# A bidirectional Mamba-2 layer with an FP6 feed-forward: time steps projected with standing weights, tail on centred rows, idle products, new step orders

## The chip, the cores and the metric

The kernel runs on the 8 NeuronCores of one Trainium2 chip, each with a part of the work and with no exchange between them. The metric is the device time of the slowest core in microseconds (us), as the median of several runs.

## What is computed

The input x is 2 rows of 2048 tokens with 256 channels. With d = one of two directions (forward, and the same on the reversed sequence with its own convolution, dt bias, A, D and norm weights):

```python
x = x + sum over d of mamba2_d(layernorm(x))
x = x + ffn(layernorm(x))

def mamba2(x):                              # D_INNER 512, D_STATE 128, 8 heads of 64
    z, xBC, dt = split(x @ W_in.T)          # 512, 768 and 8 columns
    xBC = silu(causal_conv4(xBC))           # 4 taps for each channel
    xs, B, C = split(xBC)                   # 512, 128, 128
    dt = softplus(dt + dt_bias); A = -exp(A_log)
    y = ssd(xs * dt, dt * A, B, C) + D * xs # state scan in chunks of 128 tokens
    y = y * silu(z)
    return (y * rsqrt(mean(y*y) + EPS) * norm_w) @ W_out.T

def ffn(x):                                 # blocks of 32 channels: scale = max|block| / 7.5,
    return q(x) @ q(weight).T + bias        # values / scale rounded to the FP6 e2m3 grid, times scale
```

## The kernel before, in words

**Tiling.** A row of 2048 tokens is cut into 4 segments (`PARTS`) of 512 tokens (`SEG`), and a core owns one of them (`OWN`). For the other three, the light ones, it computes only what it needs of them: the projections, convolutions and time steps that give the state which enters its own segment in either direction. The own segment has 4 chunks of 128 tokens; both directions make 8 chunk steps n = 0 to 7.

**Stages.** (1) SyncE's queue loads one segment after another, between them the weights in cuts (`W_CUTS`) and the constants `cb`. (2) Tokens are normalised (DVE `statistics` L868, POOL `group_rstd` L1381 and `normalise` L1387, with DVE's `group_shift` L879 between), transposed on PE (`turn_xn` L600), and split into a high and a low fp32r part by ACT (`take_hi` L1199) and DVE (`take_lo` L891). (3) `project_x` (L574, six products 128x512 for each of the 21 channel blocks, 5 for each light segment and 6 for the own) writes one of four PSUM banks; ACT copies it (`take_x` L1226) and puts the centre tap into the bank (`center` L1252), DVE adds two or three taps (`tap1`, `tap2`, `tap0`, all L983), POOL adds the fourth of some blocks (`tap0_add` L1425) from what ACT scaled (`tap0_mul` L1266). The bank is free when DVE's last tap has read it. (4) `project_dt` (L637, L639) makes the time steps, DVE sums them (`take_dt` L899) and applies the softplus in 15 small steps (`soften`). `project_z` has the form of `project_x` and feeds `take_z` (L1230). (5) PE's `cumulate` (L658 to L664) makes running sums of dt*A, ACT their exponentials (`exp_coef` L1242), and then come the light states (`turn_lx` L690, DVE `weigh` L1012, `light_state` L699). (6) For each chunk step n: `front_x` and `front_e` (L733 to L741) on PE, ACT's two exponentials (`decays` L1307), DVE's `make_m`, then `from_state`, `to_state`, `diag_t`, `diag_m` (L775), DVE's `decayed_yo` and `make_y`, POOL's `gate` (L1445), ACT's `square` (L1313), POOL's `rms_mean` and `rms_pow`. (7) The tail, for each of 4 chunks i: `make_u` (DVE L1064), `turn_u` (PE L789), `take_uT` (ACT L1324), `out_proj` (PE L798), then DVE's `x2_sum` (residual, L1072), `x2_stats`, `x2_aggr`, POOL's `tail_var` (L1468) and `tail_pow` (L1480), DVE's `round_norm` (L1088) and the quantisation (`round_amax` L1094 to `round_sub` L1133), POOL's `dequant_mul` (L1485), `turn_qd` (PE L805), `take_xdT` (ACT L1329), `ffn` (PE L813), `tail_out` (DVE L1139) and the store.

**What sets the order.** Each engine runs a list of step names written out by hand (`ORDER`); the n-th time a name stands there it runs for the n-th item. An engine does its list strictly in order, and a step waits on semaphores at its head, so everything behind a waiting step on that engine waits too. PE's `take(bank, ...)` waits until the previous user of a bank has been read. At the start PE issues `WARM_UPS` = 22 products of zeros.

```python
def project_dt(g):                          # before: the tokens stand, the 16 weight columns move
    for t in range(Q):
        for kk in range(KD):
            pe.matmul(dt_bank[:, at:at + 2 * HEADS], xnh[:, g % 2, kk, cols], wdt[:, kk, :], ...)
            pe.matmul(dt_bank[:, at:at + HEADS], xnl[:, g % 2, kk, cols], wdt[:, kk, 0:HEADS], ...)
```

## Time and profile before

| what | us |
|---|---|
| median of 3 runs (lowest, highest) | 162.35 (161.97, 162.75) |
| profiled execution, its own time | 162.32 |
| its span, first to last instruction, slowest core (core 5) | 159.8 |
| spans of the other seven cores | 156.4 to 158.4 |
| busy on core 5: PE, DVE, ACT, POOL | 142.3, 124.1, 104.6, 98.5 |

A span is what the profiler sees between a core's first and last instruction; the execution's own time holds 2.5 us more. Times in the views are us from the start of the span of the core named. The granted clock is given as a share of TensorE's full 2.4 GHz, so 0.50 is 1.2 GHz.

### The profile page before, as it was taken

What the parts mean: (1) busy time and instruction counts of PE and PEld (TensorE: products, weight loads), DVE (VectorE), ACT (ScalarE), POOL (GpSimd) and SP (SyncE); (2) the same over time, 40 slices, a digit from 0 to 9 for tenths busy, and PEclk for the clock granted to TensorE, in tenths of its full rate; (3) what the DMA queues carried; (4) which work ended last, traced back from release to release, by engine and by line L of the source; (5) the groups of instructions that cost most, each with busy time, mean ns of one, the idle gap of its engine ahead of it and who ended that gap; (6) DMA issues with size and microseconds to landing.
All of it is one profiled execution on the core that took longest, in us unless ns stands there. A gap on an engine that the chain in (4) does not pass through costs nothing.

```text
span 159.8 us, 2704 instructions; the slowest of 8 cores (156.4 to 159.8 us)
## 1 busy us (share of the span) xinstructions
PE 142.3 (89%) x808; PEld 106.1 (66%) x808; DVE 124.1 (78%) x268; ACT 104.6 (66%) x165; POOL 98.5 (62%) x125
## 2 busy tenths in 40 slices
PE   7957499999999979999999999999999999984473
PEld 2335378989887747865656677876976778962341
DVE  1445738999999999939387999997566798499962
ACT  3064927999999999997979972489984522410010
POOL 1664986899754100189353669797897975765251
PEclk9999659999999999999999999999999999999879
DMA  5899920000000000000000000000000000000011
GB/s 141 180 277 314 348 121 4 2 0 2 2 0 0 4 2 0 0 0 0 0 4 0 0 4 0 2 0 4 2 0 0 0 4 0 0 2 0 2 63 68
DMA packets 3262, 6.21 MB, mean 39 GB/s; under 512 B 560, under 2 KB 1840, under 8 KB 3248
## 3 DMA queue, kind: packets, MB, share of 16 engines
q1 hardware_dynamic: 3248, 6.04, 12.5%
q8 instruction: 6, 0.10, 0.2%
q14 instruction: 8, 0.07, 0.1%
HBM read 5.52 MB, written 0.52 MB: 38 GB/s over the span
## 4 chain that ended last, share of the span: by engine, by line
PE 73%; issue 10%; DVE 6%; POOL 6%; ACT 4%; DVEq 0%; POOLq 0%; ACTq 0%
PE bank L574 19%; PE bank L775 9%; PE bank L699 7%; PE bank L827 5%; PE bank L751 4%; PE bank L759 3%; PE bank L600 3%; PE bank L767 2%; PE bank L690 2%; PE bank L738 2%; PE bank L724 2%; PE bank L639 2%; PE bank L741 2%; PE bank L733 2%; PE bank L637 2%
## 5 line engine op out<-in xcount | busy, mean ns | idle before, releaser
L574 PE MATMUL bank<-xnh,wih 128*128 128x512 f32 x42 | 18.8, 448 | 3.7 <-DVE xnl L891 2.0
L1425 POOL TENSOR_TENSOR space_o<-space_o,tap 128x512 f32<-128x512 f32 x11 | 14.5, 1331 | 7.6 <-DVE space_o L983 4.2
L574 PE MATMUL bank<-xnh,wil 128*128 128x512 f32 x42 | 17.3, 412 | 0.0
L574 PE MATMUL bank<-xnl,wih 128*128 128x512 f32 x42 | 17.3, 411 | 0.0
L775 PEld LDWEIGHTS bank<-space_x,space_a 128*128 128x128 f32 x128 | 15.3, 192 | 2.6 <-issue 2.3
L1252 ACT ACTIVATE bank<-bank,cb 128x512 f32<-128x512 f32 x21 | 15.7, 753 | 0.2
L775 PE MATMUL bank<-space_x,space_a 128*128 128x64 f32 x128 | 15.2, 272 | 0.0
L1012 DVE TENSOR_TENSOR space_x<-bank,wl 128x512 f32<-128x512 f32 x12 | 8.2, 689 | 6.9 <-PE bank L699 6.3
L983 DVE SCALAR_TENSOR_TENSOR bank<-space_a,cb,bank 128x512 f32<-128x512 f32 x18 | 13.1, 747 | 0.5 <-ACT bank L1252 0.5
L574 PEld LDWEIGHTS bank<-xnh,wih 128*128 128x128 f32 x42 | 8.5, 202 | 6.5 <-issue 3.0
L1307 ACT ACTIVATE space_a<-bank 128x512 f32<-128x512 f32 x16 | 9.0, 593 | 5.7 <-PE bank L741 5.6
L1425 POOL TENSOR_TENSOR space_b<-space_b,tap 128x512 f32<-128x512 f32 x8 | 10.3, 1294 | 3.8 <-ACT tap L1266 3.8
L699 PE MATMUL bank<-space_x,btl 128*128 128x512 f32 x24 | 11.6, 599 | 0.2 <-DVE st L1020 0.2
L1226 ACT ACTIVATE space_a<-bank 128x512 f32<-128x512 f32 x15 | 8.9, 604 | 4.0 <-PE bank L574 3.9
L1445 POOL TENSOR_TENSOR space_a<-space_a,sz 128x512 f32<-128x512 f32 x8 | 10.6, 1330 | 0.2
L983 DVE SCALAR_TENSOR_TENSOR space_o<-rawo,cb,space_o 128x512 f32<-128x512 f32 x15 | 10.8, 765 | 0.0
L1313 ACT ACTIVATE space_n<-space_a 128x512 f32<-128x512 f32 x8 | 5.0, 626 | 8.7 <-POOL space_a L1445 8.7
L1037 DVE SCALAR_TENSOR_TENSOR space_a<-space_a,bank 128x1024 f32<-128x1024 f32 x8 | 9.7, 1210 | 0.0
L574 PEld LDWEIGHTS bank<-xnl,wih 128*128 128x128 f32 x42 | 8.3, 198 | 2.1
L574 PEld LDWEIGHTS bank<-xnh,wil 128*128 128x128 f32 x42 | 8.5, 202 | 1.3
L1401 POOL CAST pc<-cs 128x64 bf16<-128x64 f32 x1 | 0.2, 237 | 14.7 <-DVE cs L967 14.7
L827 PE MATMUL bank<-tap 128*128 128x512 bf16 x22 | 7.9, 542 | 1.2 <-DVE tap L1169 1.2
(204 smaller groups left out, 419.6 us busy)
## 6 DMA issues: line engine op xcount, KB each, us to landing
space_x<-x_light SPq DMA_DIRECT2D x2, 512.0 KB, 9.2
space_o<-w_in_t SPq DMA_DIRECT2D x2, 384.0 KB, 6.5
cb<-cblock SPq DMA_DIRECT2D x1, 640.0 KB, 10.5
space_x<-x_light SPq DMA_DIRECT2D x2, 256.0 KB, 3.2
space_o<-w_in_t SPq DMA_DIRECT2D x1, 512.0 KB, 8.9
xo<-x_own SPq DMA_DIRECT2D x1, 512.0 KB, 10.8
wo<-w_out_t SPq DMA_DIRECT2D x1, 512.0 KB, 9.6
out<-space_a SPq DMA_DIRECT2D x4, 128.0 KB, 1.8
```

Source lines behind the costliest of these rows:

```text
L574: done = pe.matmul(place, left[a](kk), right[b](kk), start=(at == 0), stop=(at == len(pairs) - 1))
L699: pe.matmul(state_bank[:], btl[:, s % 2, t, :], xd[:, i % 2, :], start=(t == 0), stop=(t == Q - 1)).then_inc(light_done, 1)
L775: last = pe.matmul(yd_bank[:, h * HD:(h + 1) * HD], ee[:, n % 2, h * P:(h + 1) * P], xd[:, n % 2, h * HD:(h + 1) * HD], start=False, stop= ...
L827: pe.matmul(wide_bank[:], zeros[:, 0:P], zeros, start=True, stop=True)
L983: v.scalar_tensor_tensor(sum_out(k, which), raw_of(k, shift_of(k, which)), tap_weight(k, which), sum_in(k), ALU.mult, ALU.add).then_inc(do ...
L1012: v.tensor_tensor(heads(xd[:, i % 2, :]), heads(x_bank(i)[:]), over_heads(wl[:, i * HEADS:(i + 1) * HEADS]), ALU.mult).then_inc(lx_taken, 1)
L1037: v.scalar_tensor_tensor(heads(ee[:, n % 2, :], P), heads(ee[:, n % 2, :], P), 1.0, g_bank[:, cols].unsqueeze(1).to_broadcast([P, HEADS, P ...
L1226: a.activation(to, proj_bank(k)[:], ACT.Copy).then_inc(x_taken, 1)
L1252: a.activation(proj_bank(k)[:], proj_bank(k)[:], ACT.Identity, scale=tap_weight(k, PAD), bias=c("conv_b", k, 1)).then_inc(act_center_made, 1)
L1307: a.activation(ee[:, n % 2, half * DI:(half + 1) * DI], e_bank(half)[:], ACT.Exp).then_inc(e_taken, 1)
L1425: g_.tensor_tensor(conv_of(k), conv_of(k), tap[:, i % 2, :], ALU.add).then_inc(pool_conv_done, 1)
L1445: g_.tensor_tensor(yy[:, n % 2, :], yy[:, n % 2, :], sz[:, chunk(n), :], ALU.mult).then_inc(gated, 1)
```

## The change

1. **Time steps.** `project_dt` lets the weights stand and 512 tokens move: 4 products 128x512 for each segment where there were 16 small ones. `wdt` grows from 16 to 224 columns, zero but for 16 of them, and a shifted window of it places each segment's results in rows 32g to 32g+15 of one bank. The result has channels on partitions, so ACT copies it (`take_dtT`) and PE transposes it (`turn_dt`, 4 transposes). POOL clears `wdt` among its first fills, and ACT's `weight_high` waits for that.
2. **Tail.** `own_rows` puts the residual into a bank of its own (banks 2 and 3) by a product with the identity and `out_proj` adds to it; DVE's `x2_sum` goes, statistics and `round_mean` read the bank. `round_mean` subtracts the mean alone, so it no longer waits for POOL's `tail_pow`; the reciprocal deviation is multiplied into the block scales (`round_back`, 8 columns) that dequantise. ACT's `take_x2` copies the sum out for the bias. The last chunk is dequantised on DVE (`dequant_last`) and not on POOL.
3. **Idle products.** `keep_warm`: 3 products of zeros, 6 times (5 at the start, one between the `ffn` steps), from a tile `idle` of their own.
4. **Orders.** All four lists are new.

```diff
     "tensor": """
-        turn_xn turn_xn project_x project_x turn_xn project_x turn_xn project_x project_x project_x project_dt
+        keep_warm turn_xn turn_xn keep_warm keep_warm project_x project_x project_x project_x turn_xn
+        keep_warm turn_xn keep_warm project_x project_x project_x project_dt turn_xn turn_xn project_x
...
+            def keep_warm(i):
+
+                after_holder(wide_bank)
+                for _ in range(3):
+                    pe.matmul(wide_bank[:], zeros[:, 0:P], zeros, start=True, stop=True)
+
...
+                lo = DT_AT - g * DT_ROWS
+                pairs = [(kk, one) for one in (xnh, xnl) for kk in range(KD)]
+                for at, (kk, one) in enumerate(pairs):
+                    last = pe.matmul(dt_bank[:], wdt[:, kk, lo:lo + P], one[:, g % 2, kk, :],
+                                     start=(g == 0 and at == 0), stop=(g == PARTS - 1 and at == len(pairs) - 1),
+                                     skip_group_check=True)
+                last.then_inc(dt_projected, 1)
+
+            def turn_dt(i):
+                pe.wait_ge(dt_copied, 1)
+                take(dt_bank, dt_summed, 1)
                 for t in range(Q):
...
+            def own_rows(i):
+
+                pe.wait_ge(own_loaded, 16)
+                take(sum_bank(i), x2_summed, i + 1)
+                pe.matmul(sum_bank(i)[:, 0:DM], ident, xo[:, chunk(Q + i), :], start=True, stop=False, skip_group_check=True)
+
...
-            def round_norm(i):
-                dve.wait_ge(trs_made, i + 1)
+            def round_mean(i):
+
+                dve.wait_ge(mean2_made, i + 1)
                 need(dve, qx_made, i - 1)
-                v.tensor_scalar(xn2[:, i % 2, :], x2[:, i % 2, :], tmv[:, i % 2, 0:1], trs[:, i % 2, :],
-                                ALU.subtract, ALU.mult).then_inc(xn2_made, 1)
+                v.tensor_scalar(xn2[:, i % 2, :], sum_bank(i)[:, 0:DM], tmv[:, i % 2, 0:1], None,
+                                ALU.subtract).then_inc(xn2_made, 1)
...
+            def round_back(i):
+
+                dve.wait_ge(trs_made, i + 1)
+                dve.wait_ge(rinv_made, i + 1)
                 need(dve, dequantised, i - 1)
...
+                v.tensor_scalar(back[:, i % 2, :], scl[:, i % 2, :], trs[:, i % 2, :], None, ALU.mult).then_inc(back_scaled, 1)
...
+            def take_dtT(i):
+                act.wait_ge(dt_projected, PARTS)
+                a.activation(dtT, dt_bank[:], ACT.Copy).then_inc(dt_copied, 1)
...
+            def take_x2(i):
+
+                act.wait_ge(xn2_made, i + 1)
+                need(act, x2_biased, i - 1)
+                a.activation(x2[:, i % 2, :], sum_bank(i)[:, 0:DM], ACT.Copy).then_inc(x2_summed, 1)
+
...
+                g_.memset(wdt[:].bitcast(F32), 0.0).then_inc(wdt_cleared, 1)
```

**PE, where segment 1 arrives.** L574 (L594 after) is `project_x`, L600 (L620 after) `turn_xn` on segment 1, L587 `keep_warm`. Before, two channel blocks of segment 0 stand ahead of this place:

```order
L574 MATMUL bank<-xnh,wih 128x512
L574 MATMUL bank<-xnh,wil 128x512
L574 MATMUL bank<-xnl,wih 128x512
L600 MATMUL bank<-cb,space_x 128x128 x4
L574 MATMUL bank<-xnh,wih 128x512
L574 MATMUL bank<-xnh,wil 128x512
L574 MATMUL bank<-xnl,wih 128x512
```

And now, with four blocks ahead of it:

```order
L594 MATMUL bank<-xnh,wih 128x512
L594 MATMUL bank<-xnh,wil 128x512
L594 MATMUL bank<-xnl,wih 128x512
L620 MATMUL bank<-cb,space_x 128x128 x4
L587 MATMUL bank<-idle 128x512 x3
L620 MATMUL bank<-cb,space_x 128x128 x4
L587 MATMUL bank<-idle 128x512 x3
L594 MATMUL bank<-xnh,wih 128x512
L594 MATMUL bank<-xnh,wil 128x512
L594 MATMUL bank<-xnl,wih 128x512
```

Blocks 2 and 3 of segment 0 moved ahead of the first transposes of segment 1, and idle products stand behind each pair of transposes.

**ACT, around the exponentials of the running sums.** L1226 (L1271 after) is `take_x`, L1252 (L1301) `center`, L1230 (L1279) `take_z`, L1242 (L1291) `exp_coef`. Before:

```order
L1226 ACTIVATE rawo<-bank 128x512
L1252 ACTIVATE bank<-bank,cb 128x512
L1226 ACTIVATE rawo<-bank 128x512
L1230 ACTIVATE sz<-bank 128x512
L1242 ACT_TABLE_LOAD
L1242 ACTIVATE coef<-bank 128x288
L1230 ACT_TABLE_LOAD
L1230 ACTIVATE sz<-bank 128x512 x2
L1266 ACTIVATE tap<-space_a,cb 128x512
```

And now:

```order
L1271 ACTIVATE rawo<-bank 128x512
L1301 ACTIVATE bank<-bank,cb 128x512
L1271 ACTIVATE rawo<-bank 128x512
L1301 ACTIVATE bank<-bank,cb 128x512
L1279 ACTIVATE sz<-bank 128x512 x2
L1291 ACT_TABLE_LOAD
L1291 ACTIVATE coef<-bank 128x288
L1279 ACT_TABLE_LOAD
L1279 ACTIVATE sz<-bank 128x512 x2
L1315 ACTIVATE tap<-space_a,cb 128x512
```

The centre tap of the last channel block (C of the own segment) and the second `take_z` moved ahead of `exp_coef`, and the fourth `take_z` up behind the third.

**DVE, at the start of the tail.** Before (L1056 `make_y`, L1072 `x2_sum`, L1077 `x2_stats`, L1088 `round_norm`):

```order
L1051 TENSOR_TENSOR space_a<-bank,coef 128x512
L1064 SCALAR_TENSOR_TENSOR space_b<-space_a,rr,cb 128x512
L1072 TENSOR_TENSOR space_b<-bank,xo 128x256
L1056 TENSOR_TENSOR space_a<-bank,space_a 128x512
L1077 BN_STATS tst<-space_b 128x6
L1083 BN_AGGR tmv<-tst 128x2
L1088 TENSOR_SCALAR space_b<-space_b,tmv,trs 128x256
L1094 TENSOR_REDUCE amax<-space_b 128x8
```

And now (L1106 `x2_stats`, L1118 `round_mean`, L1091 `make_y`, L1099 `make_u`):

```order
L1091 TENSOR_TENSOR space_a<-bank,space_a 128x512
L1099 SCALAR_TENSOR_TENSOR space_b<-space_a,rr,cb 128x512
L1106 BN_STATS tst<-bank 128x6
L1112 BN_AGGR tmv<-tst 128x2
L1118 TENSOR_SCALAR space_b<-bank,tmv 128x256
L1124 TENSOR_REDUCE amax<-space_b 128x8
L1086 TENSOR_TENSOR space_a<-bank,coef 128x512
L1129 TENSOR_SCALAR scl<-amax 128x8
L1141 RECIPROCAL rinv<-scl 128x8
L1146 TENSOR_TENSOR space_b<-space_b,rinv 128x256
L1099 SCALAR_TENSOR_TENSOR space_b<-space_a,rr,cb 128x512
L1091 TENSOR_TENSOR space_a<-bank,space_a 128x512
```

`x2_sum` is gone, and chunk 0 of the tail is quantised up to the division (L1146) ahead of the last `make_y`.

## Rows read from the trace of the kernel before

**Rows 1.** all cores, from first to last instruction

```profile
core 0: 156.7 us, clock 0.967
...
core 5: 159.8 us, clock 0.968
```

**Rows 2.** core 5 by stretch: length, busy PE, PEld, DVE, ACT, POOL, clock, DMA

```profile
28.00:60.00 32.00, 30.00 (x179) 25.32 (x180) 31.97 (x79) 31.13 (x52) 18.75 (x21) 1.00 0.01 2
...
84.00:136.00 52.00, 51.98 (x367) 39.27 (x367) 43.99 (x60) 34.35 (x55) 39.93 (x43) 1.00 0.01 1
```

**Rows 3.** chain that ended last, core 5, start: us, length, what

```profile
12.47 3.05 PE bank L574 x12
15.52 2.84 issue
18.36 1.09 PE bank L600 x4
19.45 2.56 PE bank L574 x6
```

**Rows 4.** stretch 16 to 24 us of core 5, same columns as rows 2

```profile
16.00:24.00 8.00, 5.64 (x18) 4.70 (x19) 4.16 (x7) 4.88 (x10) 6.93 (x9) 0.59 0.63 233
```

**Rows 5.** core 0: first transposes of segment 1; L775 durations, first, last start

```profile
17.66 0.63 PE L600 MATMUL bank<-cb,space_x 128*128 128x128 f32 x4 [1.30 <-issue]
...
L775 PE MATMUL bank<-space_x,space_a x128: 219/275/275, 91.8 to 132.8; 128*128 128x64 f32 x128
```

**Rows 6.** core 5: L775, last chunk products

```profile
L775 PE MATMUL bank<-space_x,space_a x128: 219/275/275, 95.0 to 135.9; 128*128 128x64 f32 x128
```

**Rows 7.** timeline of core 5, PE: time steps of segment 0 and what follows

```profile
27.60 0.17 PE L637 MATMUL bank<-wdt,xnh 128*128 128x16 f32 x1
...
29.30 0.48 PE L574 MATMUL bank<-xnh,wih 128*128 128x512 f32 x1
```

**Rows 8.** timeline of core 5, start, length: around the running sums

```profile
65.18 0.43 PE L658 MATMUL bank<-asb,cb 128*128 128x96 f32 x2
65.36 0.60 ACT L1230 ACTIVATE sz<-bank 128x512 f32<-128x512 f32 x1
...
65.97 1.28 ACT L1242 ACT_TABLE_LOAD   x1
...
67.27 0.41 ACT L1242 ACTIVATE coef<-bank 128x288 f32<-128x288 f32 x1
...
70.56 0.67 PE L699 MATMUL bank<-space_x,btl 128*128 128x512 f32 x1
```

**Rows 9.** timeline of core 5, DVE and POOL in the tail

```profile
139.30 0.41 DVE L1088 TENSOR_SCALAR space_b<-space_b,tmv,trs 128x256 f32<-128x256 f32 x1 [1.82 <-POOL trs L1480]
...
145.70 0.42 DVE L1072 TENSOR_TENSOR space_b<-bank,xo 128x256 f32<-128x256 f32 x1
...
152.66 0.42 DVE L1133 TENSOR_TENSOR space_a<-space_a 128x256 f32<-128x256 f32 x1
153.00 0.42 DVE L1129 TENSOR_TENSOR space_a<-space_a 128x256 f32<-128x256 f32 x1
...
154.25 0.62 POOL L1485 TENSOR_TENSOR space_a<-space_a,scl 128x256 f32<-128x256 f32 x1 [0.36 <-DVE space_a L1133]
...
157.12 0.43 DVE L1139 TENSOR_TENSOR space_a<-bank,space_a 128x256 f32<-128x256 f32 x1 [0.44 <-PE bank L813]
```

**Rows 10.** groups by form: count, busy us, mean ns, idle before

```profile
L1307 ACT ACTIVATE space_a<-bank 128x512 f32<-128x512 f32 x16 | 9.0, 593 | 5.7 <-PE bank L741 5.6
...
L798 PE MATMUL bank<-wo,space_a 128*128 128x256 f32 x32 | 7.5, 384 | 0.8 <-ACT space_a L1324 0.8
...
L1088 DVE TENSOR_SCALAR space_b<-space_b,tmv,trs 128x256 f32<-128x256 f32 x4 | 1.6, 398 | 1.9 <-POOL trs L1480 1.8
...
L1120 DVE TENSOR_SCALAR space_a<-space_a 128x256 f32<-128x256 f32 x4 | 1.1, 280 | 0.0
```

**Rows 11.** timeline of core 5, POOL: low part of the z weights

```profile
20.53 2.38 POOL L1355 TENSOR_TENSOR wil<-space_o,wih 128x1024 fp32r<-128x1024 f32 x1
```

190 lines of the change are left out of this document (102 added, 88 removed).

## The prediction

> **What bounds the kernel now.** I read the cores first [rows 1]: core 5 sets the span, 3.1 us above core 0. The same work stands 3.1 us later on it at the end of the chunk steps too: the last product of L775 starts at 132.8 on core 0 [rows 5] and at 135.9 on core 5 [rows 6]. So the delay arises early and nothing later gives it back. The chain shows where [rows 3]. PE ends two channel blocks at about 15.5, stands idle 2.84 us until segment 1 is normalised, and starts its transposes at 18.36, only 0.7 us after core 0 [rows 5]. The granted clock then lies at half, 1.2 GHz, for most of 16 to 24 us (mean 0.59) [rows 4]: a block of six products takes 2.56 us where two took 3.05 before. The remaining 2.4 us of the 3.1 are this. Core 0's mean clock is as low (0.967 against 0.968 [rows 1]), so it has a half clock too, but in a place where it costs no time.
>
> The busy times by stretch say what limits the rest [rows 2]. From 28 to 60 us DVE is busy 31.97 of 32 us, ACT 31.13, PE 30.0: three engines are full, and PE, the least of them, has 2 us of waits. From 84 to 136 us PE is busy 51.98 of 52, the others have room. In the tail DVE is the queue: from the last residual sum at 145.70 its instructions follow at 0.34 us (256 columns) until POOL's last dequantisation at 154.25, and the last output is added at 157.12 to 157.55 [rows 9].
>
> The sum goes against the profiled execution, 162.32 with a span of 159.8; the median of the runs is 162.35, the same within 0.03. About 0.5% of the time, 0.8 us, is what a measurement of this kernel can tell from no change.
>
> **Part 1, the start: -2.4 us.** Blocks 2 and 3 of segment 0 (2 x 1.4 to 1.5 us by rows 3) move into the 2.84 us of idle, and idle products fill what is left, so PE never stands for as long as it did ahead of the fall. I take the half clock to go on core 5, which leaves it the 0.7 us by which its segment comes later. The 15 idle products of the start stand in waits: at most the first three lie on the path, behind the 22 warm-ups, and there ACT's `take_hi` and segment 1 are later than they. Against it stands one wait: `constants` on DVE moved ahead of `group_shift` of segment 1 and waits for ACT's `exp_alog`, which needs block 1. By the start of block 0 at 12.47 and 3.05 us for two blocks that is about 17.5 with DVE's five small steps, against 16.9 now; the transposes come at about 19.0, which is when blocks 2 and 3 end. Bounds: nothing gained (the clock falls all the same) and -3.1 (all of the distance to core 0).
>
> **Part 2, the time steps: 0.** They took 1.70 us of PE for each segment [rows 7]. The new form is 4 products of 512 columns; at L574's pace (3.05 us for 12) that is 1.0 us. 4 x 0.7 less 0.44 for `turn_dt` (4 transposes, like four of L600) saves 2.4 us of PE. But it falls where PE has 2 us of waits already and DVE and ACT are full [rows 2], so what PE saves becomes waiting for a bank. ACT gets one copy more (0.5 to 0.6 us, the form of `take_z` [rows 8]). I cost the pair at 0 here and put ACT's share into part 3. POOL's clearing of `wdt` is over long before the first weights land. Bounds: -2.4 (all shows) and +0.6 (ACT's copy alone shows).
>
> **Part 3, the new orders up to the chunk steps: -0.6 us.** The exponentials of the sums start at 67.27, `cumulate` at 65.18, the first light state at 70.56; between, PE does two blocks of z [rows 8]. ACT runs without a gap up to 67.27. Ahead of `exp_coef` ACT now has the copy (0.5), one centre tap (0.7) and one `take_z` (0.5) more and one `tap0_mul` (0.6) less, and it has done 0.4 more when segment 1 is in: +0.7 us, against 0.9 us of idle in 28 to 60 us [rows 2]. That is even. DVE's five small constants (0.7 us) leave its full stretch, two taps (1.3) enter it, three steps are done earlier: even too, as DVE waits for ACT's centre taps. So `cumulate` comes when core 0's does, less nothing, and I charge 0.4 us for POOL, which now has the low part of the z weights (2.38 us [rows 11]) ahead of its work for segment 2. What PE gains is one block of z (1.4 us) moved ahead of `cumulate` into its waits; `own_rows` for chunk 0 costs a quarter of `out_proj`, 0.43. -1.4 + 0.43 + 0.4 = -0.6. Bounds: -2.0 and +1.5 (a wait of one ACT step for each of two light states).
>
> **Part 4, the tail: -2.1 us.** From `x2_sum` of the last chunk to the last subtraction DVE has 29 instructions: 18 of 256 columns at 0.34, 6 short ones at 0.21, 5 of 8 columns at 0.12, in sum 8.0; the rows show 8.55 with the hand-over [rows 9]. Now chunk 0 and most of chunk 1 are quantised earlier, because `round_mean` doesn't wait for POOL, as `round_norm` does for 1.82 us [rows 9]. From the last `x2_stats` on there are 13 x 0.34, 4 x 0.21, 7 x 0.12 and 0.42 for `dequant_last`: 6.5 us. I take the last `out_proj` to end when it does now, because two things cancel: POOL reaches the last reciprocal root 1 us earlier (two tail steps left its way), and DVE reaches the last `make_y` 0.9 us later behind chunk 0's steps. DVE gets to the last `x2_stats` about 0.6 us after it could. So the last dequantised rows stand at 145.7 + 0.6 + 6.5 = 152.8, against 154.87 now: -2.1. Behind them transposes, copy, product, output and store stay; ACT's copies for the bias lie beside the transposes. The other three `own_rows` fill waits of `take_uT`. Bounds: -1.0 (the chain of dependent steps shows, 1 us more) and -3.5.
>
> `round_mean` now reads its rows from PSUM. The rows show `round_norm`, from SBUF, at 398 ns, and `x2_sum`, from PSUM, at 0.42 us; only `round_magic` with two constants takes 280 ns [rows 9, 10]. I take 0.42, no loss. The Trainium skill, "VectorE: DVE Perf Modes", section "Why PSUM operands drop a tier", says that fp32 from PSUM runs at the single rate, where one fp32 source in SBUF may run at the double rate. By that rule the move would cost 4 x 0.13 us on DVE, and the sum would be 0.5 us less of a gain; the trace disagrees for this form, since from SBUF it had no double rate to lose.
>
> **Sum.** -2.4 + 0 - 0.6 - 2.1 = -5.1 us. 162.3 - 5.1 = **157.2 us**.
>
> **The rivals.**
> - **The clock falls all the same.** For: POOL now makes the low dt weights and normalises segment 2 behind more of its own work, which by my estimate from rows 11 leaves PE some 1.6 us idle at 25 to 28 us, with no idle products there; and a fall cost core 5 2.4 us. Against: on core 5 the clock fell after 2.84 us of standing still [rows 3, 4], and no such stretch is left. Part 1 is lost: 159.6.
> - **What PE saves shows.** If ACT and DVE were only as full as the lock-step through four banks makes them, the 2.4 us of part 2 come off, and the new orders with them: 157.2 - 2.4 - 0.4 = 154.4. For: PE has just 2 us of waits in 32. Against: DVE is at 31.97 of 32.
> - **Slower: PE waits at `front_e` in the chunk steps.** The third `front_e` now stands before the second `diag_t`, so both its banks need ACT's second pair of exponentials, which stands behind two `tap0_mul`; PE's queue holds all else behind it. Price: a pair is 2 x 0.59 us [rows 10]; if six of the eight steps wait for a whole pair, +7.1: 164.3. It decides from 5.9 us of waits on, where PE has 0.02 of them now [rows 2]. Against: ACT is busy 34.35 of 52 us there.
> - **It doesn't do what it says:** the early gains turn into waits and the tail's chain of dependent steps takes its own back: 162.0.
>
> **How the numbers follow.** The sum as worked out 0.58; all PE work shows 0.17 (154.4); the clock falls 0.12 (159.6); nothing 0.05; slower 0.08. Faster by over 0.5% are the first three, 0.87; within 0.5% is the fourth, 0.05; slower by over 0.5% the last, 0.08. The range takes in 154.4 and 159.6 with 1 us of unknown costs on either side: 153.5 to 160.7. Outside it are the last two cases and the ends of the first.
>
> **What would show it.** In the profile after: a granted clock of 1.00 from 12 to 28 us on every core, and spans of the cores within about 1 us of each other; the distance between core 0 and core 5 at the last chunk product 0.7 us and not 3.1; time steps in groups of four 512-column products; PE with more idle than 2 us in the conv stretch, ended by DVE; the first light state about 3 us earlier on core 5 and 0 to 1 us on core 0; chunk steps with PE still full; no wait of DVE for POOL's root between the first statistics and the first maximum; and 2 us less from the last chunk product to the last output. The prediction is wrong if core 0's chunk steps end over 2 us earlier or later than now less 0.6, if a half clock stands on the slowest core ahead of the tail, or if the tail is shorter by less than 1 or more than 3.5 us.

## The result and the profile after

The changed kernel takes 159.91 us (median of 4, 158.94 to 160.31) against 162.16 us; the ratio is 0.988 [0.983, 0.993]. The forecast was 157.2: faster, as said, and inside the range, but 2.2 us were gained and not 5.1 (1.9 by the ratio). Ratios are of the executions in the chip's faster state alone and medians are of all executions, so that e10 below has a median of 162.87 us and a ratio that goes with 161.2. The profiled execution took 158.94, the shortest of the four, 1.7 us more than its longest span. The view of all cores:

```profile
core 0: 157.2 us, clock 1.000
core 1: 156.4 us, clock 1.000
core 2: 156.1 us, clock 1.000
...
core 5: 157.1 us, clock 1.000
```

Core 5 lost 2.7 us of span, but core 0 is 0.5 us longer than in [rows 1]. In the other three executions one or two cores show a mean clock of 0.989, and one of them is the longest core each time, with 157.9 to 158.5 us; the cores at full clock have 156.9 in the mean. So the profile shows an execution without a fall of the clock, while the median stands among those with one. The stretches of core 5 that answer to [rows 2, 4] (same columns):

```profile
16.00:24.00 8.00, 7.14 (x35) 4.99 (x34) 7.37 (x23) 7.93 (x15) 6.35 (x7) 1.00 0.68 227
28.00:60.00 32.00, 29.32 (x141) 21.94 (x140) 31.86 (x71) 30.79 (x48) 18.08 (x19) 1.00 0.01 1
84.00:136.00 52.00, 52.00 (x367) 39.76 (x366) 44.85 (x66) 33.31 (x57) 41.02 (x45) 1.00 0.00 1
```

In this execution the clock no longer falls in 16 to 24 us, the conv stretch is as full as it was, and PE is still full in the chunk steps. The chunk products (L775 became L800), first of core 0, then of core 5, with their first and last start:

```profile
L800 PE MATMUL bank<-space_x,space_a x128: 219/275/323, 92.2 to 134.6; 128*128 128x64 f32 x128
L800 PE MATMUL bank<-space_x,space_a x128: 219/275/323, 92.1 to 134.5; 128*128 128x64 f32 x128
```

Core 5 gained 1.4 us here; core 0 came **1.8 us later** than in [rows 5], where it was to come 0.6 earlier. The moment differs from core to core, so the mean of the eight tells more: it went from 133.4 us to 134.1. Core 0 around the running sums, timeline, each row with start and length:

```profile
63.54 0.49 DVE L997 TENSOR_TENSOR later<-later,asb 128x24 f32<-128x24 f32 x2
64.13 0.43 PE L683 MATMUL bank<-asb,cb 128*128 128x96 f32 x2
64.31 0.60 ACT L1279 ACTIVATE sz<-bank 128x512 f32<-128x512 f32 x1 [0.22 <-PE bank L594]
66.37 0.41 ACT L1291 ACTIVATE coef<-bank 128x288 f32<-128x288 f32 x1 [0.17 <-DVE cs L1002]
69.20 1.02 PE L724 MATMUL bank<-space_x,btl 128*128 128x512 f32 x2
```

The last of the sums is late on DVE, so `cumulate` starts at 64.13 (before, on this core: 62.03), and all behind it moves. On each of the eight cores the way from the last `turn_xn` to `cumulate` is 24.6 to 24.7 us, and was 23.0. The tail of core 5, DVE's timeline and then the end of the chain of waits:

```profile
131.79 0.43 DVE L1106 BATCH_NORM_STATS2 tst<-bank 128x6 f32<-128x256 f32 x1 [0.43 <-PE bank L828]
132.48 0.48 DVE L1118 TENSOR_SCALAR space_b<-bank,tmv 128x256 f32<-128x256 f32 x1
133.00 0.42 DVE L1124 TENSOR_REDUCE amax<-space_b 128x8 f32<-128x256 f32 x1
...
135.85 0.68 DVE L1091 TENSOR_TENSOR space_a<-bank,space_a 128x512 f32<-128x512 f32 x1
...
145.28 0.41 DVE L1106 BATCH_NORM_STATS2 tst<-bank 128x6 f32<-128x256 f32 x1
```

```profile
151.85 0.34 DVE space_a L1176
152.24 0.44 PE bank L839 x2
152.68 1.74 PE bank L847 x8
154.44 0.42 DVE space_a L1183
```

The 1.82 us that DVE waited for POOL's root [rows 9] are gone. From the last chunk product to the last `tail_out` it is 19.9 us now and was 21.2.

Half of that wait comes back in another form. Two instructions of the tail, `make_u` (L1099) and `round_magic` (L1157), are longer than their like, and `round_magic` runs beside POOL's `gate` (L1501). The last row is POOL's `gate` in the kernel before, on the same core:

```profile
134.71 1.22 DVE L1099 SCALAR_TENSOR_TENSOR space_b<-space_a,rr,cb 128x512 f32<-128x512 f32 x1
136.60 1.27 POOL L1501 TENSOR_TENSOR space_a<-space_a,sz 128x512 f32<-128x512 f32 x1 [1.23 <-DVE space_a L1091]
136.76 1.27 DVE L1157 TENSOR_SCALAR space_a<-space_a 128x256 f32<-128x256 f32 x1
```

```profile
137.00 1.27 POOL L1445 TENSOR_TENSOR space_a<-space_a,sz 128x512 f32<-128x512 f32 x1
```

The other three `round_magic` take 0.24 to 0.29 us. Before, this `gate` lay for the most part in DVE's 1.82 us of waiting and no `round_magic` was over 0.30 us. One of 1.26 to 1.27 us stands on all eight cores of every kernel here with the order of after's tail, and in none of those with before's. That `gate` is what holds it is read from their lying side by side; no run moved `gate` alone.

### The profile page after: what moved, and what is told of

It is laid out like the page before. It is cut to its first block, busy times and chain, and to the rows that moved or that the text cites. A ratio compares the mean times of both kernels' runs of the same rounds, so it can differ in the third digit from the quotient of the medians.

```text
span 157.2 us, 2687 instructions; the slowest of 8 cores (156.1 to 157.2 us)
## 1 busy us (share of the span) xinstructions
PE 142.5 (91%) x788; PEld 101.6 (65%) x790; DVE 127.1 (81%) x269; ACT 107.0 (68%) x170; POOL 99.3 (63%) x125
## 4 chain that ended last, share of the span: by engine, by line
PE 44%; DVE 15%; issue 5%; ACT 1%; DVEq 0%; ACTq 0%
PE bank L800 8%; PE bank L724 7%; PE bank L776 4%; PE bank L784 3%; PE bank L594 3%; PE bank L763 2%; PE bank L749 2%; PE bank L766 2%; PE bank L758 2%; PE bank L792 2%; PE bank L715 2%; DVE bank L1018 2%; DVE space_b L1099 1%; PE bank L828 1%; PE bank L740 1%
## 5 line engine op out<-in xcount | busy, mean ns | idle before, releaser
L594 PE MATMUL bank<-xnh,wih 128*128 128x512 f32 x42 | 17.8, 424 | 2.6 <-DVE space_o L1018 1.3
L594 PE MATMUL bank<-xnl,wih 128*128 128x512 f32 x42 | 16.6, 395 | 0.0
L594 PE MATMUL bank<-xnh,wil 128*128 128x512 f32 x42 | 16.6, 395 | 0.0
L1301 ACT ACTIVATE bank<-bank,cb 128x512 f32<-128x512 f32 x21 | 15.7, 755 | 0.4
L800 PEld LDWEIGHTS bank<-space_x,space_a 128*128 128x128 f32 x128 | 15.2, 192 | 1.1 <-issue 0.9
L800 PE MATMUL bank<-space_x,space_a 128*128 128x64 f32 x128 | 15.3, 272 | 0.0
L594 PEld LDWEIGHTS bank<-xnh,wih 128*128 128x128 f32 x42 | 7.9, 188 | 7.1 <-issue 5.6
L1501 POOL TENSOR_TENSOR space_a<-space_a,sz 128x512 f32<-128x512 f32 x8 | 11.1, 1383 | 1.7 <-DVE space_a L1091 1.6
L1018 DVE SCALAR_TENSOR_TENSOR space_o<-rawo,cb,space_o 128x512 f32<-128x512 f32 x15 | 11.3, 788 | 0.1
L1271 ACT ACTIVATE space_a<-bank 128x512 f32<-128x512 f32 x15 | 8.9, 596 | 2.9 <-PE bank L594 2.9
L1072 DVE SCALAR_TENSOR_TENSOR space_a<-space_a,bank 128x1024 f32<-128x1024 f32 x8 | 9.7, 1211 | 0.3 <-ACT space_a L1356 0.2
L594 PEld LDWEIGHTS bank<-xnl,wih 128*128 128x128 f32 x42 | 7.9, 188 | 1.9
L1443 POOL TENSOR_SCALAR space_x<-space_x,rstd,shift 128x256 f32<-128x256 f32 x12 | 6.5, 560 | 4.0 <-DVE shift L914 4.0
L1315 ACT ACTIVATE tap<-space_a,cb 128x512 f32<-128x512 f32 x12 | 8.6, 718 | 0.3 <-POOL space_o L1481 0.3
L594 PEld LDWEIGHTS bank<-xnh,wil 128*128 128x128 f32 x42 | 7.9, 189 | 1.3
```

What stands on the lines that cost most here:

```text
L594: done = pe.matmul(place, left[a](kk), right[b](kk), start=(at == 0), stop=(at == len(pairs) - 1))
L800: last = pe.matmul(yd_bank[:, h * HD:(h + 1) * HD], ee[:, n % 2, h * P:(h + 1) * P], xd[:, n % 2, h * HD:(h + 1) * HD], start=False, stop= ...
L1018: v.scalar_tensor_tensor(sum_out(k, which), raw_of(k, shift_of(k, which)), tap_weight(k, which), sum_in(k), ALU.mult, ALU.add).then_inc(do ...
L1072: v.scalar_tensor_tensor(heads(ee[:, n % 2, :], P), heads(ee[:, n % 2, :], P), 1.0, g_bank[:, cols].unsqueeze(1).to_broadcast([P, HEADS, P ...
L1271: a.activation(to, proj_bank(k)[:], ACT.Copy).then_inc(x_taken, 1)
L1301: a.activation(proj_bank(k)[:], proj_bank(k)[:], ACT.Identity, scale=tap_weight(k, PAD), bias=c("conv_b", k, 1)).then_inc(act_center_made, 1)
```

## Experiments

All were timed beside the kernel before on the same chip; the ratio is to it. The stations below are last or first starts on core 0 (from the views of single lines), at full clock from 16 us to the last chunk product in each. The first column differs by a microsecond between executions of one kernel (in after again, e15, it is 38.4 on core 0), the distances between the next four by 0.1 to 0.2 us.

| kernel | last turn_xn | cumulate | first light state | last chunk product | last make_y | last tail_out |
|---|---|---|---|---|---|---|
| before | 39.0 | 62.0 | 67.4 | 132.8 | 133.1 | 154.1 |
| after | 39.5 | 64.1 | 69.2 | 134.6 | 136.0 | 154.6 |
| e3 | 40.6 | 65.7 | 70.8 | 136.2 | 137.5 | 156.1 |
| e5 | 38.5 | 64.5 | 70.1 | 136.8 | 138.1 | 156.7 |
| e7 | 38.8 | 61.8 | 67.2 | 132.6 | 132.9 | 154.5 |
| e10 | 38.9 | 62.5 | 70.1 | 135.6 | 137.0 | 155.6 |
| e11 | 39.2 | 62.2 | 67.5 | 133.4 | 136.0 | 154.6 |
| e12 | 38.9 | 64.6 | 70.0 | 135.9 | 138.4 | 157.0 |
| e13 | 39.4 | 62.4 | 67.7 | 133.7 | 135.0 | 153.6 |
| e14 | 38.4 | 64.3 | 69.6 | 135.6 | 136.9 | 155.5 |

### The idle products and the start: e1, e2, e6, e7

**e1**, after without any idle product:

```diff
-        keep_warm turn_xn turn_xn keep_warm keep_warm project_x project_x project_x project_x turn_xn
-        keep_warm turn_xn keep_warm project_x ...
+        turn_xn turn_xn project_x project_x project_x project_x turn_xn turn_xn project_x ...
```

> After with the six keep_warm steps taken out, nothing else. Theory A (the products hold the clock at the start): the granted clock falls to about 0.6 in 16 to 24 us on at least one core, that core's last chunk product comes some 2 to 3 us later than the others', and the kernel takes 161.5 to 162.5 us. Theory B (four projection blocks ahead of the third turn hold it by themselves): clock 1.00 on every core and 159.9 us, or 0.1 to 0.3 less since nothing waits behind an idle product.

162.93 us, ratio 1.012 [1.006, 1.019], 3 us over after. Core 1 by stretch (length, busy PE, clock, DMA):

```profile
12.00:16.00 4.00, 2.50 (x8) 0.56 0.98 304
16.00:20.00 4.00, 4.00 (x12) 0.59 1.01 341
```

PE's blocks run at half clock, up to 15 us on core 4, up to 19 on core 1, and a fall is there on all eight cores. Theory A stands and B falls; A undercounted, since it looked for one slow core and left out the tail. This edit takes the last three idle products away too, and from the last chunk product to the last output it is 21.1 to 21.6 us on the eight cores, not 19.9 to 20.0. At the last chunk product the loss is 2.1 us in the mean of the cores.

**e2**, before with only the idle products and their tile:

```diff
-        turn_xn turn_xn project_x project_x turn_xn project_x turn_xn project_x ...
+        keep_warm turn_xn turn_xn keep_warm keep_warm project_x project_x turn_xn project_x keep_warm
+        turn_xn keep_warm project_x ...
```

> Before with the six keep_warm steps at the same places and their own tile of zeros, nothing else. Theory A: clock 1.00 on all cores, last chunk product at 132.4 to 133 us on every core (in the profile of before 132.4 to 132.9 on the cores with full clock, 135.9 on the slowest), and 159.5 to 160.5 us, about what the whole change gives. Theory B: same as before, 162.2 us.

163.15 us, 1.015 [1.009, 1.020]: **slower than before**, against both theories. Core 4 by stretch:

```profile
12.00:16.00 4.00, 2.85 (x12) 1.00 0.98 313
16.00:18.00 2.00, 0.00 (x0) 0.98 1.05 329
18.00:22.00 4.00, 3.68 (x12) 0.58 0.64 228
```

The products keep the clock to 16 us, where PE has waits anyway; then it stands for 3.5 us, up to 18.3, with no work in its queue that is ready, and the half clock comes at 18 to 22 us, on projections that are on the path. Before has most of its half clock at 12 to 16 us (0.63 on core 0), where it costs little. So a fall was moved from a free place to a dear one on six cores. Cores 2 and 5 stay at 1.00 up to 28 us, and their last chunk products start at 133.2 and 133.7 us; on the six it is 135.3 to 136.6. The tail is longer too, 21.9 to 22.5 us where before has 21.2 to 21.8, with a clock of 0.50 to 0.68 at 148 to 152 us.

**e7**, before with idle products and blocks 2 and 3 ahead of the third turn:

```diff
-        keep_warm keep_warm project_x project_x turn_xn project_x keep_warm turn_xn keep_warm project_x
+        keep_warm keep_warm project_x project_x project_x project_x turn_xn keep_warm turn_xn keep_warm
```

> Before with the idle products and with projection blocks 2 and 3 ahead of the third turn on TensorE, nothing else moved. The idle products alone made before slower (clock at half on all cores from 18 to 23 us, when TensorE stood without work from 16 to 18). Theory E (the products keep the clock only where the projections fill 14 to 18 us, so the two edits work together): granted clock 1.00 from 12 to 28 us on most cores, mean span of the cores 156 to 157 us, slowest within 1.5 us of the mean, kernel 158.8 to 160.0 us. Rival (in before's order of ScalarE and POOL the blocks 2 and 3 come too late to fill that stretch): clock at half somewhere in 14 to 24 us on most cores, 161.5 to 163 us.

160.37 us, 0.992 [0.989, 0.996]; core 0 by stretch:

```profile
8.00:12.00 4.00, 2.79 (x17) 1.00 0.97 294
12.00:16.00 4.00, 4.00 (x18) 1.00 1.02 321
16.00:20.00 4.00, 3.95 (x22) 1.00 1.01 311
```

Theory E holds for the clock of the start and is 0.4 us short in time. The idle products alone don't do it (e2), nor do the moved blocks in after's order (e1); both together do. The moved blocks alone in before's order weren't run. But the mean of the eight spans is 157.5, as in before (157.4 over 26 executions). Only the slowest core came nearer, from 157.5 to 160.3 us (mean 158.9) to 158.1 to 159.0; a part is outside the spans, which brought up e6. This run has the idle products between the `ffn` steps too, and in before's tail they don't help: at 148 to 152 us the clock is 0.50 to 0.74 on all eight cores, and four of them take 21.9 to 22.4 us from the last chunk product to the last output. So 1.3 us is not the price of the start alone.

**e6**, before with the zeros in a tile of their own:

```diff
-            v.memset(tap[:, 0, 0:DI // 2], 0.0).then_inc(idle_zeros, 1)
+            v.memset(idle[:], 0.0).then_inc(idle_zeros, 1)
```

> Before with the one change that the zeros of the start-up products lie in a tile of their own and not in tap; no idle products, all orders as before. The four kernels run so far that have this tile all spend 1.8 to 1.9 us outside the slowest core's span, before spends 2.6 to 2.7. If the tile (or what goes with its place in memory) is the cause: spans as in before, time 0.8 us shorter, about 161 us. If not: 161.7 us and 2.6 us outside the span.

161.72 us, 0.998 [0.994, 1.002], 2.5 us outside the slowest span in the median. The tile is not the cause. Every kernel run here that has idle products or after's tail spends 1.8 to 2.0 us there in the median, so about 0.7 us of each one's time against before is outside the spans, whichever of the two it has; what they are stays open.

### The tail: e4, e8, e9

**e4**, before with after's tail, no idle products:

```diff
-... make_u decayed_yo make_u x2_sum make_y x2_stats x2_aggr round_norm round_amax x2_sum ...
+... make_u x2_stats x2_aggr round_mean round_amax decayed_yo round_scale ... make_u make_y ... dequant_last
```

> Before's order of steps up to the last chunk step and before's time steps, no idle products; from there on after's tail (own_rows, round_mean, take_x2, round_back, dequant_last, in after's order). Theory A: last chunk product as in before (132.4 to 133 us on cores with full clock), from there to the last tail_out 20.0 us instead of 21.3 to 21.7, kernel 1.3 to 1.7 us faster than before: 160.5 to 160.9 us. As the prediction had it: 2.1 us, 160.1 us. Rival (the tail's gain only comes with the new chunk order): under 0.8 us, 161.4 us or more.

161.47 us, 1.002 [0.997, 1.006], no gain. On core 0 the last chunk product starts at 134.3 and the last output at 156.8: 22.5 us, longer than before's 21.3, because the eight products of the last ffn took 3.08 us at a lower clock, while `make_y` of the last chunk came 2.6 us behind its product, as it does in e11. On core 1, at full clock to the end, it is 21.2.

**e9**, after without its last three idle products:

```diff
-        own_rows turn_u ... turn_qd ffn turn_qd ffn keep_warm turn_qd turn_qd ffn ffn
+        own_rows turn_u ... turn_qd ffn turn_qd ffn turn_qd turn_qd ffn ffn
```

> After without the last keep_warm step alone (the three idle products between ffn1 and the third turn_qd); the five at the start stay. Theory H (all that the tail gains is that TensorE's clock stays at 1.00 through the last ffn, since without any idle product it fell there and the tail took 21.4 to 21.6 us instead of 20.0): clock 1.00 up to 150 us, 0.7 to 0.8 after it, eight products of the last ffn 3.1 us instead of 1.74, last chunk product to last output 21.4 to 21.6 us, kernel 161.0 to 161.6 us. Rival (the last wait is too short for the clock to fall, the two five-step kernels differ by what went ahead): 159.9 us.

161.09 us, 0.998 [0.994, 1.001]. Core 5 by stretch and the end of its chain:

```profile
148.00:152.00 4.00, 1.80 (x7) 0.82 0.07 25
152.00:156.00 4.00, 4.00 (x10) 0.50 0.19 68
```

```profile
151.60 0.34 DVE space_a L1176
151.99 0.69 PE bank L839 x2
152.68 3.43 PE bank L847 x8
156.13 0.42 DVE space_a L1183
```

The last ffn takes 3.43 instead of 1.74 us. In the tail cores 0 to 3 kept their clock and their 19.9 us (core 0: 153.9 less 134.0); cores 4 to 7 did not, with 21.0 to 21.8 us, and the slowest counts. So theory H is half right: three idle products carry 1.2 us of the kernel's time, but at full clock the new steps gain 1.3 us by themselves. Before falls to half clock in its tail as well, on all eight cores, but on five of them only ahead of the last ffn, and there it takes 21.2 to 21.3 us.

**e8**, after with the last chunk's steps ahead of chunk 0's quantisation:

```diff
-... round_amax decayed_yo round_scale round_inv round_div make_u make_y round_exp ... round_mean make_u
+... decayed_yo round_mean round_amax make_u make_y round_scale ... round_tie make_u round_add round_mean
```

> After, with the last chunk's decayed_yo and make_y on VectorE ahead of the quantisation of chunk 0 (they stand behind seven of its steps in after), and make_u3 ahead of its last steps. Theory F (the last out_proj comes 10.2 us behind the last chunk product instead of 8.8 since make_y7 and make_u3 stand behind quantisation steps, and this is what the tail falls short by): make_u3 and the last out_proj 1.0 to 1.5 us earlier, last output 0.4 to 1.0 us earlier, kernel 159.0 to 159.5 us. Rival G (from 132 us on VectorE is busy without a gap, so the order of its steps there changes nothing): last output within 0.3 us of after's, 159.7 to 160.1 us.

On core 0 the last `out_proj` comes 9.6 us behind the last chunk product (after: 10.2), but the last output 20.2 behind it (20.0): what `out_proj` gained was lost again on DVE, and F falls. No `round_magic` is long here; `round_div`, which now runs beside `gate`, takes 1.29 us. The time, 161.35 us (0.997 [0.993, 1.001]), is worse than G said: core 7 has a clock of 0.83 from 136 to 156 us in the profiled execution, and its span is the longest, 158.4 us. The same three products did not keep the clock there; that this comes of PE's waits lying otherwise is likely and not shown.

### The middle: e3, e5, e10, e11 to e16

**e3**, after with the old time steps:

```diff
-        project_x turn_dt project_halo ...
+        project_x project_halo ...
-... take_x take_dtT take_lb ...
+... take_x take_lb ...
```

> After with the time steps projected in the old way (tokens standing, 64 small products a core, no copy take_dtT and no turn_dt), all other steps in after's order. Theory A (the 0.5 us copy on ScalarE and the longer chain to take_dt cost time, TensorE's saving is hidden behind the conv stretch): last chunk product 0.3 to 0.8 us earlier, kernel 159.2 to 159.6 us. Rival (TensorE's 2.4 us do show): 161 to 162.3 us. No difference (within 0.3 us) would clear this part of the loss in the conv stretch.

161.63 us, 1.002 [0.998, 1.006]: 1.7 us slower than after, so theory A falls and the saving shows, in this order. PE is busy 4.00 of 4 us in every stretch from 28 to 40 us (after: 3.4 to 3.9), the last transposes come 1.1 us later on core 0 and 2.0 in the mean of the eight, `cumulate` 1.6 and 2.4. A part of it is the clock: six of the eight cores fall in the profiled execution, five at 11 to 16 us and core 2 at 28 to 32. Between cores at full clock the old form costs 1.1 to 1.3 us of span (157.9 against 156.9 and, in e15, 156.6).

**e5** and **e10** moved the running sums up in after:

```diff
-... soften tap1 sum_later sum_later tap2 sum_later sum_later tap1 sum_later sum_later tap2 tap0 tap1
-        take_sums tap2 light_weight weigh ...
+... soften tap1 sum_later sum_later sum_later sum_later sum_later sum_later tap2 tap1 tap2 take_sums
+        tap0 light_weight weigh weigh weigh weigh tap1 tap2 ...
```

> After, with the chain of the running sums moved ahead of the convolutions again: on VectorE sum_later0 to 5 in a row behind tap1 of block 18, take_sums right behind tap2 of block 19, light_weight ahead of tap1 and tap2 of block 20, which go behind the fourth weigh; on ScalarE exp_coef ahead of the centre of block 20 and of take_z1; z block 3 behind light state 3 on TensorE, as in before. Theory C (after's clean cores lose 1.1 to 1.8 us since this chain, and with it the light states, stand behind convolution work that is not urgent, and the 65.4 us from the first light state to the last chunk product don't get shorter by it): the cumulate products start 0.8 to 1.3 us earlier, first light state and last chunk product 0.6 to 1.2 us earlier, kernel 158.7 to 159.3 us. Rival D (the loss sits ahead of the sums, in VectorE and ScalarE work that must be done either way): first light state at the same time within 0.3 us, z block 3 then costs 1.4 us of the stretch behind, kernel 160 to 161.3 us.

164.45 us, 1.015 [1.009, 1.020]. The last sum starts at 61.9 on core 0, `cumulate` only at 64.5: my edit had left `project_z1` ahead of it on PE, whose bank waited for the convolution that I had put behind the sums. It tells nothing of C or D. e10 put `cumulate` ahead of it and left the rest of DVE's order:

```diff
-        project_z turn_lb project_z cumulate ...
+        project_z turn_lb cumulate project_z ...
```

> After with the running sums alone moved up: on VectorE tap2 of block 18 and tap1 of block 19 go behind sum_later5, and TensorE's cumulate goes ahead of project_z1, so that no z block stands between the sums and it (in the kernel e5 it stood behind project_z1, whose bank waits for a convolution that had been moved behind the sums: cumulate came 2.6 us after the last sum). Theory C: cumulate 1.0 to 1.5 us earlier, first light state 0.5 to 0.7 us earlier, since TensorE has three z blocks between them (4.2 us), kernel 159.2 to 159.5 us. Rival D: take_sums comes at the same time as in after (VectorE has the same work ahead of it), light_weight and light states too: 159.7 to 160.1 us.

162.87 us, 0.999 [0.994, 1.004]. Timeline of core 0:

```profile
62.52 0.43 PE L683 MATMUL bank<-asb,cb 128*128 128x96 f32 x2 [0.66 <-issue]
65.77 0.60 ACT L1279 ACTIVATE sz<-bank 128x512 f32<-128x512 f32 x1 [2.25 <-PE bank L594]
67.68 0.41 ACT L1291 ACTIVATE coef<-bank 128x288 f32<-128x288 f32 x1
68.12 0.40 DVE L1006 TENSOR_TENSOR wl<-dts,coef 128x96 f32<-128x96 f32 x1 [0.94 <-ACT coef L1291]
```

`cumulate` comes 1.6 us earlier (1.0 earlier behind the last transposes), but the exponentials 1.3 us later: ACT now waits 2.25 us for z block 1, which stands ahead of them in its queue. Neither C nor D had this. A step moved up on one engine is only as early as what stands ahead of it on the next.

**e11** took before's middle whole: e7's start, before's orders to the last chunk step, after's tail and its idle products.

> Before's orders from the start to the last chunk step and before's time steps, with after's idle products, blocks 2 and 3 ahead of the third turn, and after's tail with its idle products. Theory C+H (start and the last idle products carry the gain, after's new order of the middle costs 1.1 us at full clock): last chunk product 132.6 to 133.1 us as in e7, from there to the last output 20.0 to 20.7 us, kernel 158.2 to 159.2 us, faster than after. Rival (after's middle isn't slower once the start is at full clock): 159.9 us or more.

159.85 us, 0.991 [0.987, 0.994], level with after, not faster: the rival's number and not C+H's. `cumulate` and the light states are 1.7 to 1.9 us earlier than in after, the tail is 21.2 us long instead of 20.0. The first statistics of the tail on core 0, in e11 and then in e13:

```profile
131.97 0.43 DVE L1102 BATCH_NORM_STATS2 tst<-bank 128x6 f32<-128x256 f32 x1 [1.31 <-PE bank L824]
```

```profile
130.98 0.43 DVE L1102 BATCH_NORM_STATS2 tst<-bank 128x6 f32<-128x256 f32 x1 [0.43 <-PE bank L824]
```

In before's chunk order `out_proj` of chunk 0 starts 3.4 us ahead of the last chunk product (130.0 against 133.4); in after's it starts 4.7 us ahead, so DVE waits 0.9 us less for it with `make_y` behind it. The other 0.4 of the 1.3 us isn't accounted for. No core is below 0.998 in any of this run's six executions, where after has fallen cores in three of four; at full clock its cores are 0.5 to 0.7 us longer than after's (157.3 against 156.9 and 156.6).

**e12**, e11 with standing weights:

```diff
-        ... turn_xn project_x project_dt project_x project_halo ...
+        ... turn_xn project_dt project_x turn_dt project_x project_halo ...
-... center take_x take_hi ...
+... center take_dtT take_x take_hi ...
```

> The kernel before this one, with the time steps projected with weights standing (turn_dt behind block 11, take_dtT ahead of take_x of block 11). In after's order the old form cost 1.0 us at full clock (e3), since TensorE was busy without a gap from 28 to 40 us there. Theory I (it is the same in before's order, where TensorE also is busy without a gap from 18 to 44 us): 0.5 to 1.0 us faster than e11. Rival (in before's order VectorE and ScalarE set the pace of that stretch, so only the 0.5 us copy shows): 0 to 0.5 us slower than e11.

161.98 us, 1.003 [1.000, 1.006]: 2.1 us slower than e11, against theory I and beyond its rival. `project_dt` of the own segment is moved up here as well.

**e13**, e11 with after's orders from the light states on:

```diff
 tensor, from the fourth light state:
-        project_z turn_lx light_state light_state turn_lx turn_lx light_state ... diag_t out_proj diag_m
+        project_z turn_lx light_state light_state turn_lx light_state ... diag_m out_proj from_state diag_t diag_m
```

> e11 (idle products, blocks 2 and 3 ahead of the third turn, before's orders and time steps up to the light states, after's tail) with after's orders from the light states on: TensorE from turn_lx6, VectorE from weigh4, ScalarE from silu_own0, POOL from pool_center0. Theory K (after's order of the steps up to the light states costs 1.1 to 1.3 us there, its order of the chunk steps costs nothing by itself and lets the tail run in 20.0 instead of 21.2 us, and the two hide each other): last chunk product within 0.5 us of e11's, from there to the last output 20.0 to 20.3 us, kernel 158.4 to 159.1 us, under after and under e11 (159.85). Rival (after's chunk order needs the z block ahead of the light states, and loses 1.4 us in the stretch from the first light state to the last chunk product): last chunk product 1.0 to 1.5 us later than in e11, kernel 159.8 to 160.3 us.

159.26 us, 0.983 [0.980, 0.987]. Last chunk product 0.3 us later than in e11, tail 19.9 us: theory K, 0.2 us above its time.

**e14**, e13 with standing weights, `project_dt3` not moved:

```diff
-        ... project_x project_dt project_x project_halo ...
+        ... project_x project_dt project_x turn_dt project_halo ...
-... take_x take_hi center ...
+... take_x take_hi take_dtT center ...
```

> e13 with the time steps projected with weights standing, project_dt3 left behind block 11 (e12 moved it ahead of the block, where TensorE then waited 1.0 us for VectorE's low part), turn_dt behind block 12, take_dtT behind take_hi8. Theory L (the loss of 2.1 us in e12 came of that placing, and TensorE's saving of 2.4 us does show where it is full from 20 to 44 us): 0.5 to 1.0 us faster than e13. Rival M (with before's order VectorE and ScalarE hold the pace behind 44 us, so the copy on ScalarE only costs): 0 to 0.8 us slower than e13. More than 1.2 us slower: the standing form itself, not the placing, costs before's order those 2 us.

161.00 us, 0.994 [0.992, 0.996], 1.7 us slower than e13. Core 0, DVE and then ACT:

```profile
43.86 0.42 DVE L934 TENSOR_REDUCE sp<-bank 128x128 f32<-128x256 f32 x1 [0.93 <-PE bank L665]
```

```profile
45.11 0.34 ACT L1287 ACTIVATE sp<-sp 128x160 f32<-128x160 f32 x1 [0.74 <-DVE sp L947]
```

It was the form and not the placing of e12, and L falls. Products, copy on ACT, transposes and then `take_dt` is a longer chain, and two engines that had no such wait in e13 wait for it. In the mean of the eight cores the last transposes come 1.1 us earlier than in e13 and `cumulate` 1.8 later. DVE's wait is 0.9 of these 1.8; the rest is not traced to a wait.

**e15** and **e16** are after and e13 again, side by side, with no edit:

> The changed kernel itself once more, beside the next one on the same chip, to set the two against each other: 159.6 to 160.2 us, ratio to before 0.985 to 0.990.

> e13 once more. Theory K: 0.5 to 1.0 us under the changed kernel, 159.0 to 159.5 us, ratio to before 0.981 to 0.985. If the two lie within 0.3 us of each other, the order up to the light states costs nothing that the whole kernel shows.

159.64 us (159.11 to 160.38, 10 runs; 0.991 [0.987, 0.994]) and 158.36 us (158.18 to 159.01, 6 runs; 0.982 [0.978, 0.986]). The version with before's middle is faster than the changed kernel by 1.3 us, more than the 0.5 to 1.0 of theory K, and than the kernel before by 3.2. The two differ on every core and in how often a core falls. At full clock the spans are 156.6 us in e15 and 156.1 in e16 in the mean. In five of e15's ten executions one to three cores have a clock of 0.988 or 0.989, with 158.0 us in the mean, and in none of e16's six. The five executions of e15 without a fall have a median of 159.26 us, 0.9 above e16.

## Why the prediction was right and wrong

**Part 1, the start (-2.4): right mechanism, the size off by about one half, and the fall made rarer, not removed.** In the profiled execution the clock is 1.00 on all cores and the distance between cores 0 and 5 went from 3.1 to 0.1 us. But before with this start gains 1.3 us (e7), 0.7 of it outside the spans and with a half clock in its tail, and the changed kernel still has a fallen core in eight of the 14 executions of after and e15. Where these fall isn't in a profile; in e3 and e9, which share the start, most do so at 11 to 16 us. I priced it on the slowest core of one execution, at 159.8 us; in 26 others the slowest had 158.9 in the mean. I also took the clock for a matter of one core: e1 and e2 put all eight, or six, at half, at a cost of 1.5 to 3 us, tail included. The six groups of products are worth 3 us in after's order, 1.2 of it the last group's (e9), and less than nothing in before's.

**Part 2, the time steps (0): wrong step.** "What PE saves becomes waiting for a bank" is refuted by e3 in after's order, where the old form costs 1.7 us, 1.1 to 1.3 of it at full clock. In before's order the new form costs 1.7 to 2.1 us (e14, e12), and the waits point to the chain that I never priced: copy, transposes, `take_dt`, with DVE 0.93 and ACT 0.74 us idle, which is a part of it and not all. It is not one term but depends on the order around it.

**Part 3, the orders up to the chunk steps (-0.6): the step that failed.** Measured as a pair with part 2 it is **+1.3 us** (e16 to e15; 0.9 without the executions with a fallen core), near the upper bound of 1.5 and of the other sign. Against before's middle (0.982, 0.983) the orders alone give 1.002 (e3), the standing weights alone 0.994 (e14), both together 0.991 (e15): each alone costs more than the two together, so the 1.3 us is the pair's and is not divided between them. "`cumulate` comes when core 0's does" was wrong: from the last transposes to `cumulate` it is 23.0 us in before, e7, e11 and e13, 24.6 in after, 25.7 and 25.9 in e12 and e14. I had set the steps that ACT and DVE gain and lose ahead of it against each other and called each "even", in a stretch where DVE was at 31.97 of 32 us. On DVE my own terms weren't even: two taps (1.3 us) in, constants (0.7) out, and three steps done earlier without a number. Of the 1.6 us, 0.3 comes back between `cumulate` and the first light state. My sign for being wrong, that core 0's chunk steps end over 2 us from now less 0.6, has come: 134.6 against 132.2. The z block saved little too: the way from the first light state to the last chunk product is 65.4 us in before and after, 66.0 in e13, which has the block in it: 0.6 us for the 1.4 forecast. `own_rows` cost what I gave it: with it, and all else in that stretch as before, the way is 65.9 (e11), 0.5 more. Which of the moved steps makes the 1.6 us stays open; my two attempts to move single steps (e5, e10) each built a new wait.

**Part 4, the tail (-2.1): right in kind, 0.8 too large, and not by itself.** Last chunk product to last output fell by 1.3 us. The last `x2_stats` starts 10.8 us behind the last chunk product on core 5, where I had 10.4, and from there to the dequantised rows it is 6.9 us and not 6.5. I had taken the end of DVE's 1.82 us of waiting as a gain, but 1.0 us of it is now in the one long `round_magic`; e8 shows the same microsecond on `round_div`. DVE is busy 19.32 of 20 us from 132 to 152 us on core 5, so it may well delay the last output; no run without it shows by how much. Two conditions weren't in my sum: without the last idle products a half clock takes 1.2 us back (e9), and with before's chunk order it is 21.2 us (e11), because `out_proj` of chunk 0 comes too late. So after's chunk order, priced at nothing, is what e13 gains over e11.

**Together**, by the ratios: start -1.2 us (0.992, e7), tail with chunk order -1.6 (from there to 0.982, e16), middle with standing weights +1.4 (from there to 0.991, e15), which makes -1.5; the first measurement of the change has -1.9, with an interval that overlaps. The first two come from different chips, and the 0.7 us outside the spans is booked with the start, though e4 has it without an idle product; so the division is rough. Of the rivals the first came in part. "The clock falls all the same" named 159.6, near the time measured, but the whole of part 1 isn't lost: the clock falls on one to three cores in about half of the executions, which then take 159.7 to 160.4 us where the others take 158.9 to 159.5. The rival on which all that PE saves shows, at 154.4, is far off, and PE isn't waiting in the chunk steps either (52.00 of 52 us busy). That the time lies inside the stated range is owed to the range's width: three of the four parts were too large.

`round_mean` from PSUM takes 483 ns, and `round_norm` from SBUF took 398 [rows 10], where I had 0.42: 4 x 0.085, 0.3 us on DVE. The rule of the Trainium skill that I had weighed ("VectorE: DVE Perf Modes", "Why PSUM operands drop a tier") had given an estimate of 0.5 us; the trace agrees with its direction, not with my "no loss". The group by form on core 5 in after:

```profile
L1118 DVE TENSOR_SCALAR space_b<-bank,tmv 128x256 f32<-128x256 f32 x4 | 1.9, 483 | 0.1
```

## What to carry to other kernels

Where two engines are full, an order is one thing: price a moved step by the time of the next hand-over (here the last running sum), and not by adding up each engine's work. Price a stall that only one core has by its distribution over executions, not by one profile, and look for it in all executions after the change as well. Here idle products paid where real work followed them without a gap (e7); ahead of a gap they moved the half clock to where it costs (e2). A wait that goes away on one engine is not all gain if another engine's long instruction lay in it. And take a large change apart: one part of this one took back 1.3 of the 3.2 us that the others gave.

## What the hardware showed that I had not expected

Equal work on two cores can lie on both sides of the clock's fall: in e9 core 0 with 1.77 of 4 us busy at 148 to 152 us kept 1.00, core 5 with 1.80 fell to 0.82 and then 0.50. Three products of 128x512 in after's tail were enough to hold it on all eight cores of the profiled execution; in e8's they weren't on core 7. A DVE instruction of 0.28 us took 1.27 beside a POOL instruction of 1.27 us, on every core. The time outside the spans is not constant: 2.5 to 2.7 us in the median for before and e6, 1.8 to 2.0 for all others.
